# A two-layer graph network kernel: attention, experts, one GNN block and feed-forward rebuilt, aggregation counts stored as 16-bit integers

### What is the reference?

```python
h = x @ W                                              # _L0_gnn: graph attention
e = jnp.exp(-leaky_relu(al[src] + ar[dst], 0.1))
h_prime = segment_sum(e[:, None] * h[dst], src) / (segment_sum(e, src)[:, None] + EPS)
return elu(h_prime)

probs = softmax(x_flat @ w_gate + b_gate)              # _L0_ffn: top-1 of 8 experts, 1024 -> 512 -> 1024
h = relu(einsum('nd,edm->enm', x_flat, W1) + b1[:, None, :])
y = einsum('enm,emd->end', h, W2) + b2[:, None, :]
out = y[argmax(probs), arange(n)] * max(probs)[:, None]

h = relu(_sage_layer(x, ..., W_self0, W_neigh0, b0))   # _L1_gnn: h @ W_self + mean_of_neighbours @ W_neigh + b
out = _sage_layer(h, ..., W_self1, W_neigh1, b1)

x = act_qdq(x)                                         # _L1_ffn: each act_qdq scales by the maximum of the whole tensor
up = act_qdq(x @ lpbq_dequant(w_up).T)
gate = act_qdq(x @ lpbq_dequant(w_gate).T)
sig = fixed_qdq_u16(sigmoid(gate))
gate = act_qdq(gate * sig)
o = act_qdq(gate * up)
return o @ lpbq_dequant(w_down).T
```

### What does the change do?

- The counts for the aggregation are copied to 16-bit integers on VectorE, tile by tile, and stored from there, between the stores of the attention's counts; the aggregation reads them as such.
- Attention: the sum of the two sides, and the negative part of the elu, move from VectorE to ScalarE; the split of h is spread over the first steps.
- Experts: the list of tokens by slot is made by ten small products of one-hot matrices, without memory. Biases are loaded to all partitions by GpSimd's queue and added by VectorE, without products on TensorE; relu moves behind the turn. The first expert's weights and the first GNN weight are loaded early.
- The four neighbour and aggregate blocks become one (sage_phase), with three rotating accumulators, 16-bit counts, weights loaded and split ahead by GpSimd's queue, and the feed-forward weights quantised, turned and split inside it.
- Feed-forward works with features on the partitions and nodes along the free axis, in 18 units (two sides, three spans of 418 nodes, three blocks of the inner size); the gate side is finished before the up side. Quantised values stay integers, with their scale applied later; the result of the down product is scaled once.

The diff, cut to its core:

```diff
@@ graph_hidden_phase, sync
-            sp.wait_ge(s_added, U)
-            for t in range(T):
-                sp.dma_start(g.turned_dram[t].rearrange("p (j c) -> p j c", c=P), graph.counts[:, :, t * P:(t + 1) * P]).then_inc(s_turned_out, 16)
             for t in range(T):
                 sp.wait_ge(s_flipped, GROUPS * t + GROUPS)
                 sp.dma_start(g.counts_dram[t], blocks[t % 2]).then_inc(s_counts_out[t % 2], 16)
+                sp.wait_ge(s_turned, t + 1)
+                sp.dma_start(g.turned_dram[t], turned[t % 2]).then_inc(s_turned_out[t % 2], 16)
@@ vector
+            def take_turned(t):
+                if t == 0:
+                    dve.wait_ge(s_added, U)
...
+                dve.tensor_copy(turned[t % 2].rearrange("p (j c) -> p j c", c=P), graph.counts[:, :, t * P:(t + 1) * P]).then_inc(s_turned, 1)
@@ attention_phase
-                link(dve.tensor_tensor(sums[:], left, right, ALU.add))
-                link(dve.scalar_tensor_tensor(leaky[:, p], sums[:], NEG_SLOPE, sums[:], ALU.mult, ALU.max))
+            def leak(t, p, m):
+                dve.wait_ge(s_sums, t + 2)
+                dve.scalar_tensor_tensor(leaky[:, p], sums[:], NEG_SLOPE, sums[:], ALU.mult, ALU.max).then_inc(s_leaky, 1)
...
-                dve.tensor_scalar(below[:], ps_h[:, p, :], inv[:, p:p + 1], 0.0, ALU.mult, ALU.min).then_inc(s_below, 1)
+                act.activation(below[:], ps_h[:, p, :], ACT.Relu, scale=neg_inv[:, p:p + 1]).then_inc(s_elu_parts, 1)
...
+            def add_sides(t, p, m):
+                act.wait_ge(s_left, t + 1)
+                act.wait_ge(s_leaky, t + 1)
+                for j in range(T):
+                    ins = act.activation(sums[:, j, :], ps_left[:], ACT.Identity, bias=g.sides[:, j, 1:2])
+                ins.then_inc(s_sums, 1)
@@ expert_phase
-            for t in range(T):
-                pool.indirect_dma_start(g.slot_token_dram, bass.IndirectOffsetOnAxis(slot_written[:, t:t + 1], 0),
-                                        g.token_id[:, t:t + 1], None).then_inc(s_scatter, 16)
-            pool.wait_ge(s_tokens, 16)
...
+            pe.wait_ge(s_slot, 15)
+            for t in range(T):
+                last = pe.matmul(ps_hidden[:, 0:S], at_row[:, t, :], at_tile[:, t, :], start=t == 0, stop=t == T - 1)
+            last.then_inc(s_listed, 1)
...
+                pool.dma_start(b1_t[:, p, :], b1[ds(expert, 1), :].broadcast_to([P, M])).then_inc(s_b1[p], 16)
...
-                for side in (0, 1):
-                    pe.matmul(ps_hidden[:], g.ones_r[0:1, :], b1_t[0:1, p, side, :], start=(side == 0), stop=False)
...
+                dve.tensor_tensor(hidden[:, p, :], ps_hidden[:], b1_t[:, p, :], ALU.add).then_inc(s_biased, 1)
...
-                dve.tensor_copy(y[:, p, :], ps_y[:, p, :]).then_inc(s_y_taken, 1)
+                dve.tensor_tensor(y[:, p, :], ps_y[:, p, :], b2_t[:, p, :], ALU.add).then_inc(s_y_taken, 1)
@@ neighbour_phase and aggregate_phase (twice) -> sage_phase (once), TensorE's list
+            for s in range(T + 1):
+                if s < T:
+                    turn_feat(s)
+                if s:
+                    multiply(0, s - 1, s - 1, q_near(0, s - 1))
+            for t in range(T):
+                add_up(0, t)
+                if t:
+                    turn_out(t - 1)
+                multiply(1, T + t, t, q_own(0, t))
+            for t in range(T):
+                multiply(2, 2 * T + t, t, q_near(1, t))
+                if t == 0:
+                    turn_out(T - 1)
+                else:
+                    turn_w(t - 1)
+            for t in range(T):
+                add_up(1, t)
+                multiply(3, 3 * T + t, t, q_own(1, t))
@@ sage_phase, weights (GpSimd's queue; a slot is free once its rest is made)
+            def load_w(m, k):
+                if k >= 3:
+                    pool.wait_ge(s_w_low, w_index(m, k - 3))
...
+                pool.dma_start(w_raw[m][k % 3], w_sources[m][k * P:(k + 1) * P, :]).then_inc(s_w_in[k % 3], 16)
@@ sage_phase, ScalarE: a half of the weights is overwritten once its last product is done
+            def w_highs(m, first, end):
+                for k in range(first, end):
+                    act.wait_ge(s_w_in[k % 3], 16 * w_loads(m, k))
+                    w_done(act, m - 1, k)
+                    act.activation(w[:, 0, k, :], w_raw[m][k % 3], ACT.Copy).then_inc(s_w_high, 1)
@@ sage_phase, one product
+            def multiply(m, f, t, q):
...
+                if q >= 3:
+                    pe.wait_ge(s_taken, q - 2)
                 for k in range(K):
+                    if t == 0 and m:
+                        pe.wait_ge(s_w_low, w_index(m, k))
+                    last = products(pe, ps_acc[:, q % 3, :], lambda s, k: feat_t[:, p, s, k, :], lambda s, k: w[:, s, k, :], k, k == 0, k == K - 1)
@@ feed_forward_phase, gate and up
-                            last = pe.matmul(ps_gate_up[:, p, side, 0:I], normed_t[:, p, l, k, :], weight(r, side, k), start=(k == 0 and n == 0), stop=(k == K - 1 and n == 2))
+                    ins = pe.matmul(ps_ring[:, u % 4, 0:b - a], w_gu[:, side * KI + i, r, k, :], q_t[:, l, k, a:b], start=n == 0, stop=n == STEPS - 1)
@@ feed_forward_phase, VectorE after the gate side
+            gate_q(0)
+            gate_q(1)
+            measure(SIDE)
+            gate_q(2)
+            for i in range(KI):
+                gated(i)
+                measure(SIDE + 1 + i)
+            widest_of(2, part_c[:])
...
+            for u in range(SIDE + 5, 2 * SIDE):
+                measure(u)
+            dve.wait_ge(s_measured, 2 * SIDE)
+            widest_of(3, part_u[:])
...
+            top_of(3)
+            scale_of(3)
+            for i in range(KI):
+                together(i)
+            widest_of(4, part_o[:])
@@ build
-        g.turned_dram = dram("turned_dram", (T, P, NP))
+        g.turned_dram = dram("turned_dram", (T, P, NP), U16)
...
-            for n in (0, 1):
-                neighbour_phase(nc, g, n, ins[f"L1_gnn_W_neigh{n}"], w, nodes, ffn_sources)
-                aggregate_phase(nc, g, n, ins[f"L1_gnn_W_self{n}"], ins[f"L1_gnn_b{n}"], w, nodes)
+            sage_phase(nc, g, [ins[f"L1_gnn_W_{side}{n}"] for n in (0, 1) for side in ("neigh", "self")], [ins[f"L1_gnn_b{n}"] for n in (0, 1)],
+                       ffn_sources, w, nodes)
```

More of the change, by code:

```diff
@@ L100, in step @@
                 stage(t, t % 2, t // 2)
-    if pairs is None and first >= end:
+    if unrolled or pairs is None and first >= end:
         for s in range(count + deepest):
@@ new lines, in sage_phase @@
+        ps_acc = ps("ps_acc", [P, 3, D])
+        w_scale, w_inv = g.before[:, 0:D // W_BLOCK], g.before[:, D // W_BLOCK:2 * D // W_BLOCK]
+        y = [pair[:, p, :].bitcast(F32) for p in (0, 1)]
+        x2 = [four[:, p, :] for p in (0, 1)]
+        normed = [four[:, 2 + p, :] for p in (0, 1)]
+        work, relued = four[:, 0, :], four[:, 1, :]
+        bias_rows = [four[:, 2, :], pair[:, 0, :].bitcast(F32)]
+        out_t = pair
+        rows = [four[:, 2 + p, :] for p in (0, 1)]
+        w_turned = pair
@@ new lines, in pieces @@
+        def pieces(i):
+            rows_in, cols_in = ffn_sources[0].shape[0], ffn_sources[2].shape[1]
+            if i < 2 * rows_in // P:
+                o = i % (rows_in // P)
+                return [(0, D, ffn_sources[i // (rows_in // P)][o * P:(o + 1) * P, :])]
+            found, at = [], (i - 2 * rows_in // P) * D
+            end = at + D
+            first = at
+            while at < end:
+                o, c = divmod(at, cols_in)
+                width = min(cols_in - c, end - at)
+                found.append((at - first, width, ffn_sources[2][o * P:(o + 1) * P, c:c + width]))
+                at += width
+            return found
@@ new lines, in _ @@
+            for t in range(T):
+                if t + 2 < T:
+                    load_counts(T + t + 2)
+                if t:
+                    store_x3(t - 1)
+                    if t + 1 < T:
+                        load_x2(t + 1)
+                if t + 2 < T:
+                    load_feat(3 * T + 2 + t)
+            store_x3(T - 1)
+            for p in (0, 1):
+                sp.wait_ge(s_x2_out[p], 16 * (T // 2))
+                sp.wait_ge(s_x3_out[p], 16 * (T // 2))
+        @block.gpsimd
@@ new lines, in _ @@
+            w_lows(1, 0, 6)
+            keep(0, T - 1)
+            w_lows(1, 6, K)
+            for t in range(T):
+                if t:
+                    add_own(t - 1)
+                mean(0, t)
+                if t + 1 < T:
+                    counts_low(t + 1)
+                if t:
+                    low(T + t - 1, out_t)
+            w_lows(2, 0, 6)
+            add_own(T - 1)
+            w_lows(2, 6, K)
+            quantise(0)
+            keep(1, 0)
+            low(2 * T - 1, out_t)
@@ L1408, in _ @@
+            finish(T - 1)
         @block.scalar
         def _(act):
-            def weights(t, p, m):
-                if isinstance(t, int) and t == 0:
```

(110 more changed lines are left out.)

1546 lines of the change are left out of this document (825 added, 721 removed).

### What did one profiled run look like?

One profiled execution on the slowest core, in us unless ns is written; L12 is line 12 of the kernel. 1 busy time (PEld: TensorE's weight loads), 2 busy tenths in 40 slices (PEclk: granted clock), 3 DMA queues, 4 the chain that ended last, 5 costly groups with the idle time before them and its releaser, 6 DMA issues. The chain is left out here.

```text
span 1757.9 us, 18199 instructions
## 1 busy us (share of the span) xinstructions
PE 1391.7 (79%) x6208; PEld 1072.4 (61%) x6209; DVE 836.9 (48%) x1259; ACT 363.8 (21%) x464; POOL 68.2 (4%) x75
## 2 busy tenths in 40 slices
PE   1999539889605999947997999959949999579528
PEld 1777427777502444425885888847838888469517
DVE  6999156777420212125533222134645444355575
ACT  5222253334301111103113111120021000112100
POOL 0000002111021000000100000000000000000000
PEclk9999869989756999977998999979979999789759
DMA  4100732332256355546626434345445333510002
GB/s 167 36 26 15 225 128 74 134 101 73 81 90 210 144 203 203 216 191 239 232 115 224 126 125 128 108 191 188 159 175 187 137 129 119 206 45 0 0 0 117
DMA packets 83434, 231.39 MB, mean 132 GB/s; under 512 B 8724, under 2 KB 35622, under 8 KB 76085
## 3 DMA queue, kind: packets, MB, share of 16 engines
q1 hardware_dynamic: 77253, 210.37, 34.1%
q0 software_dynamic: 3488, 11.54, 2.0%
q10 hardware_dynamic: 2640, 8.80, 1.2%
HBM read 155.30 MB, written 75.39 MB: 131 GB/s over the span
## 5 line engine op out<-in xcount | busy, mean ns | idle before, releaser
L166 PE MATMUL neighbour_ps_out<-w_sage,neighbour_feat_t 128*128 128x512 f32 x960 | 227.3, 398 | 18.4 <-DVE w_sage L149 15.9
L166 PE MATMUL aggregate_ps_own<-w_sage,aggregate_feat_t 128*128 128x512 f32 x960 | 221.7, 390 | 0.0
L166 PEld LDWEIGHTS neighbour_ps_out<-w_sage,neighbour_feat_t 128*128 128x128 f32 x960 | 183.9, 193 | 58.2 <-issue 15.9
L1648 PE MATMUL aggregate_ps_sum<-neighbours,aggregate_counts 128*128 128x512 f32 x800 | 189.1, 396 | 36.3 <-DVE aggregate_counts_rest L1591 36.3
L166 PEld LDWEIGHTS aggregate_ps_own<-w_sage,aggregate_feat_t 128*128 128x128 f32 x960 | 179.5, 188 | 36.8
L1648 PEld LDWEIGHTS aggregate_ps_sum<-neighbours,aggregate_counts 128*128 128x128 f32 x800 | 153.1, 192 | 69.4 <-DVE aggregate_counts_rest L1591 37.1
L166 PE MATMUL attend_ps_h<-hidden_split,attend_weights 128*128 128x512 f32 x600 | 152.5, 416 | 6.3 <-DVE attend_weights L742 6.3
L166 PEld LDWEIGHTS attend_ps_h<-hidden_split,attend_weights 128*128 128x128 f32 x600 | 119.6, 201 | 35.4 <-DVE attend_weights L742 6.5
L592 PE MATMUL hidden_ps_h<-w_gnn,hidden_normed_t 128*128 128x512 f32 x480 | 138.0, 418 | 0.0
L1603 DVE TENSOR_TENSOR aggregate_work<-aggregate_work,aggregate_ps_own 128x1024 f32<-128x1024 f32 x20 | 24.4, 1222 | 150.8 <-PE aggregate_ps_own L166 150.8
L592 PEld LDWEIGHTS hidden_ps_h<-w_gnn,hidden_normed_t 128*128 128x128 f32 x480 | 85.1, 193 | 13.3
(11 more groups left out here) (282 smaller groups left out, 1675.0 us busy)
## 6 DMA issues: line engine op xcount, KB each, us to landing
expert_w_t<-in_L_ffn_W SPq DMA_DIRECT2D x16, 2048.0 KB, 9.5
aggregate_feat_t<-nodes_t_dram SPq DMA_DIRECT2D x20, 1024.0 KB, 6.4
aggregate_counts_raw<-turned_dram SPq DMA_DIRECT2D x20, 640.0 KB, 4.0
nodes_t_dram<-neighbour_feat_t SPq DMA_DIRECT2D x10, 1024.0 KB
nodes_t_dram<-aggregate_out_t SPq DMA_DIRECT2D x10, 1024.0 KB, 8.3
neighbour_feat_t<-nodes_t_dram SPq DMA_DIRECT2D x10, 1024.0 KB, 4.8
aggregate_work<-in_L_gnn_W_self SPq DMA_DIRECT2D x16, 512.0 KB, 4.5
turned_dram<-graph_counts SPq DMA_DIRECT2D x10, 640.0 KB, 7.4
```

The source lines that it names most:

```text
L166: last = pe.matmul(out[:, a:b], left(l, k), right(r, k)[:, a:b], start=start and n == 0, stop=stop and n == 2)
L1648: last_mm = pe.matmul(ps_sum[:, a:a + HALF], left[:, j, :], nodes[:, j, r, a:a + HALF], start=start, stop=stop)
```

### How long did it take before?

| | |
|---|---|
| median of 3 runs | 1760.05 us |
| profiled execution, its own time | 1759.89 us |
| its span in the profile | 1757.9 us |
| PE (TensorE matmul) busy | 1391.7 us, 79% |
| PEld (TensorE weight load) | 1072.4 us, 61% |
| DVE (VectorE) | 836.9 us, 48% |
| ACT (ScalarE) | 363.8 us, 21% |
| POOL (GpSimd) | 68.2 us, 4% |
| DMA | 231.39 MB, mean 132 GB/s |

### What was expected?

The prediction took TensorE as full inside most stages, with time lost between them and where VectorE works alone. Its stage terms summed to -224, so 1536 us; a clock allowance of -14 gave 1522, range 1475 to 1590.

### What happened to the run time?

The kernel now needs 10.4% less time.

The changed kernel takes 1576.06 us (median of 4 runs, 1574.41 to 1578.66); before, beside it, 1758.37 us. The ratio is 0.8965, with a 95% interval of 0.8947 to 0.8982: 182 us less. The profiled execution took 1576.43 us, its span is 1574.8 us.

A forecast was written before the change was run, and what follows sets the result against it.

The forecast's parts named there:

- Routing by one-hot products instead of scatter and reload, -40: From routing to the first gathered row turned: two small products cut TensorE's 56.7 us wait to about 17, 40 us less.
- Expert loop without bias products, -22: Full expert loop of 217 us: bias products, 17.4 + 9.3 us, leave, but weights must come faster; 22 us less.
- GNN block, -80: GNN block, 741 us: one program hides weights and boundaries, gains about 10 us of weight turns; 80 us less.
- Quantising, -50: Feed-forward's 72 us of quantising: gate half moves under the up products, about 20 us stay; 50 us less.
- feed-forward's first product would come 22 us earlier: In the 48 us ahead of feed-forward's first product: without weight turns there, that product comes about 22 us earlier.
- Gate and up in 432 wide products for 480, -8: Feed-forward's gate and up products: 432 wide products in place of 480 take 8 us less.
- Clock, -14 on top: Where TensorE stays busy, its clock doesn't fall to 0.60 to 0.84; 14 us more allowed off the sum.
- Attention, -12: Attention, 57 of 246 us idle, mostly at its ends: adds move to ScalarE, split of h spread; 12 us less.
- 16-bit counts, -12: End of hidden features: count stores shrink by a quarter, the large block of early stores goes; 12 us less.

### Why the prediction held in its range and was 54 us too low

The forecast was 1522 us, with a range of 1475 to 1590; the kernel takes 1576.06 us for 1758.37, 182 us less. The direction, the range and the kind of cause were right. Several terms of the sum weren't, and they didn't all fail to one side, so that the time lies in the range is in part luck.

**The cause of the outcome.** TensorE's idle time fell from 366.2 to 220.3 us and its busy time by 37.2 us. Put into the old kernel alone, the new experts gave 68.4 us and the new attention 26.4; the rest (GNN block, feed-forward, 16-bit counts) gave 84.9 us with attention and experts as of before. These shares sum to 179.7 us of the 182. That fits a program in which no stage starts before the one ahead has ended.

**Routing by one-hot products instead of scatter and reload, -40: right.** From the last gate product to the first expert product it was 66.6 us and is 27.0. **Expert loop without bias products, -22: right in size, by two errors that cancel.** The loop went from 217.3 to 196.5 us. The forecast took the 26.7 us of bias products and gave some back for weights that must come faster. With the new experts alone the loop fell by 29.7 us, to 187.6, at 285 GB/s for 186. Loading the first GNN weight in this stage as well, which had no price in the forecast, then cost it 8.9 us: TensorE idles 10.4 us of the loop, for 2.4 before.

**GNN block, -80: the step that failed, 39.5 us measured.** The forecast took what a single program could hide as nearly all of the stage's idle time. TensorE idled 90.5 us of 741.2, and the stage was to get 10 us of weight turns too, so -80 asked for the idle time to vanish. Yet the same forecast said that the first rows and a switch of weights would still stall. The idle time fell to 45.9 us. Half of what stayed is the head: from the last expert product to the first GNN product 29.5 us before and 27.1 after, as the first rows are still gathered, added, normed and turned one after another, and the early weight only took away a wait of 7.9 us behind them. Another 12.1 us are new. VectorE's list quantised weight t ahead of the rest of turned weight t-1; the store of that rest and the load of rows t+1 hung on it, so the last four rounds took 14 to 17 us beside 12 us of products and turn. With the two swapped, the kernel's time fell by 17 us, and the trace has the block 16 us shorter; with the feed-forward weights left out of the block it fell by 37 us, the block by 32. What remains of the idle time are waits of 1.7 to 3.9 us for the switch of weights, features, counts and a neighbour tile. The Trainium skill, page "Perfetto Trace Analysis", section "Tensor Engine Instruction (MATMUL, LD_WEIGHTS)", says that ScalarE, VectorE and GpSimd are "strict FIFO". By that rule the order written is the order run, and the trace agrees: in the last round VectorE idled 9.0 us for rows, while the step that keeps the neighbour tile stood ready behind in its list, and for the last 3.2 us of it the rest of the turned weight as well.

**Quantising, -50: right in kind, wrong in size, 39.3 us measured.** The forecast read a window of 72 us with 19 us of TensorE work and let 20 us stay. But the last 13 of those 72 us were already down products. From the last up product to the first down product it was 59.4 us and is 20.1. What stays is mostly VectorE's three rounds of scaling, product and maximum, and TensorE's wait for them; the last round in the changed kernel's timeline:

```profile
1512.93 0.87 DVE L2017 TENSOR_SCALAR ffn_up<-ffn_up,ffn_factor 128x1250 f32<-128x1250 f32 x1
1513.83 1.46 DVE L2018 SCALAR_TENSOR_TENSOR ffn_gate<-ffn_up,ffn_gate 128x1250 f32<-128x1250 f32 x1
1515.33 1.46 DVE L2019 TENSOR_REDUCE ffn_part_o<-ffn_gate 128x1 f32<-128x1250 f32 x1
...
1517.03 0.37 PE L2167 MATMUL ffn_ps_scale<-ident,ffn_widest 128*1 128x128 f32 x1 [12.62 <-DVE ffn_widest L1961]
```

The scaling itself takes 0.87 us for the same 1250 columns, where the product and the maximum take 1.46 each. The Trainium skill, page "VectorE: DVE Perf Modes", section "What auto-detection actually checks", lets an operation with its one source and its destination in SBUF run two elements at a time, and gives an operation with two sources that speed only in 16-bit types. Scaling and product agree with it, 0.87 against 1.46 us. The maximum has one source too and took 1.46 us all the same. **Down products and the end, nothing forecast: 3.9 us longer.** After the last down product, the stores and the reloads of x share three slots, and VectorE waits about 4 us for each of the last four tiles.

**The sum itself.** The prediction said that feed-forward's first product would come 22 us earlier (measured 18.8), and then left this term out of its sum. With it, its own terms gave 1500 us after the allowance for the clock, and the miss would have been 76 us. The omission hid part of the error in the GNN block.

**Gate and up in 432 wide products for 480, -8: wrong.** The busy time of these products is 88.1 us, for 87.2. Fewer products with more columns each are nearly the same columns: 432 products of 418 or 414 columns make 180,000, and 480 of 384 make 184,320, so the most it could give was 2.3%, about 2 us.

**Clock, -14 on top: counted twice.** The granted clock of the whole rose from 0.895 to 0.933, but the stretches that were idle are the ones with the low clock, and they were already taken out by their length. The 2720 products of the GNN block took 638.1 us before and 637.0 after: nothing was left to gain there. In attention the same 600 wide products took 152.5 us and then 146.9, but these 5.6 us are part of that stage's own gain.

**Attention, -12: too small, 26.4 us by itself.** The forecast put the idle time mostly at the stage's ends. Of the gain, 18 us lie in its steady part: from the first attention product to the last gate product it is 216.3 us before and 198.1 with the new stage alone. There TensorE idled 29.8 us and idles 15.3. VectorE was the releaser of its waits, was busy 148 us and is busy 139, while ScalarE went from 83 to 114. The other 8.5 us lie ahead of the first attention product, where the split of h is spread and VectorE is busy 11.7 us for 27.9. That moving the sums shortened VectorE's chain is the likely reading of the steady part; no run moved the sums alone.

**16-bit counts, -12: won and then given back in part, 5.6 us by itself.** With the counts changed alone, their last turn ends 12 us earlier (9 in the changed kernel's trace), but casts and stores still come behind it, and the attention's first product waits 14.5 us in place of 9.3. The new order of the stores and the smaller type weren't tried apart.

### What carries over to other kernels?

When stages are closed off by borders, cut both traces at the same instructions and sum idle time by stage: a forecast may not take more than the idle time that a stage has, less the new work that it gets, and the latency of its first tile stays unless the change shortens that too. Price what is loaded early where it is loaded: here it cost the expert loop 8.9 us and took away a wait of 7.9 us in the GNN block. When work is moved into a stage as filler, write down the ring that it forms through an engine's list, its stores and its loads, and compare one round with the time of the tile that is to cover it. In the list of an in-order engine, put what frees a buffer ahead of what waits for a load.

### What did the runs show of the hardware that was not expected?

A wait of a few microseconds on TensorE can cost more than its length. After the wait of 5.22 us eight turns took 1.94 us for 1.03, and after one of 1.94 us with VectorE's two steps swapped 48 products took 12.77 us for 11.14. It isn't so after each: in the changed kernel waits of 1.87 and 2.37 us were followed by 48 products in 11.18 us and eight turns in 1.06. Ten small sums of 128 columns on ScalarE took 2.69 us where VectorE did the same in one instruction of 1.49 us, and the stage was still shorter, since VectorE was the engine that the others waited for. Through the expert loop memory traffic ran at a mean of 280 GB/s with the DMA engines busy 0.76, and TensorE's waits put down to expert weights were 2.2 us in all. Beside them stands the wait of 6.2 us that the profile puts down to nothing, and that only the runs with the early GNN weight have.
